# One block for attention and experts: group 0 prepared in the last attention batch, attention's tail done inside expert group 0

### Which function is being tuned?

```python
# attention stage
q, k, v = heads(ln(x) @ q_w.T + q_b) / 4, heads(ln(x) @ k_w.T + k_b), heads(ln(x) @ v_w.T + v_b)
attn = softmax(q @ k.T)
x1 = x + ln(merge(attn @ v) @ out_w.T + out_b)
# expert stage
xf = ln(x1)
scores = sigmoid(l2norm(xf) @ l2norm(gate_w).T)
topk_scores, topk_idx = top_k(scores, 8)
combine = one_hot_sum(topk_idx, topk_scores / sum(topk_scores))
routed = sum_e(combine[:, e] * (silu(xf @ w_gate[e]) * (xf @ w_up[e])) @ w_down[e])
shared = silu(xf @ sw_gate) * (xf @ sw_up) @ sw_down
out = x1 + ln(routed + shared)
```

### What was edited?

Both stages become one block. The expert stage's large buffers are laid over attention's at fixed offsets: the high weights over the input, transposed input, projections and q, k, v weights; the raw weights and, in place, the low weights over the first quarters' stacks; the group's own buffers over the last quarter's stack, the probabilities and the V copies. All 17 experts' raw weights now have a place of their own, so each load waits only for attention to be done with the space.

In the last batch (`last`) the group 0 work is put into given units: the load of x1, its statistics, normalization, squares, transposes, logits, routing and combine weights, the gate's norm and transposes, and loads and splits of experts 0 to 11 (high part ScalarE, low part GpSimd). Experts 12 to 16 are loaded there and split in group 0 (low part VectorE). In group 0 the rest of the last attention batch is done between experts: the last context splits, four output projections (in attention's bank `o_bank`), division, bias, norm and residual; its second half ends in group 1. The product `gated` is written into `h32` in place, and the last division takes the seed and Newton steps of the others instead of VectorE's reciprocal.

The core of the diff:

```diff
+        w_exp = [over(at0, 0, "f_w_hi", [128, ALL_E, WC], F32R), over(at1, 0, "f_w_lo", [128, ALL_E, WC], F32R)]
+        f_w_raw = over(at1, 0, "f_w_raw", [128, ALL_E, WC])
...
+            def load_w(e):
+                if e in (0, 6, 12):
+                    sp.wait_ge(st_ready, 4 * (UNITS * LAST + 16 * (e // 6 + 1)))
+                    sp.wait_ge(pv_done, UNITS * LAST + 16)
...
+            def load_cb(g, e):
+                if e == 0:
+                    wait_apart(sp, E["comb_stored"], 16 * (g + 1), f_passed["sp"])
+                    if g == 0:
+                        sp.wait_ge(st_ready, 4 * UNITS * BATCHES)
...
             def batch(b, first, last, next_last):      # sync engine
                 for s in range(3):
                     gather(b, s)
                     load_shift(b, s + 2)
+                    if last and s == 1:
+                        f_load_x(0)
+                        sp.dma_start(gate_raw[:, :], gate_w).then_inc(E["f_const_loaded"], 16)
+                        for e in range(6):
+                            load_w(e)
...
                 gather(b, 3)
                 load_shift(b, 5)
+                if last:
+                    for e in range(6, EARLY):
+                        load_w(e)
...
                 load_shift(b, 7)
+                if last:
+                    for e in range(EARLY, ALL_E):
+                        load_w(e)
+                    sp.wait_ge(E["xT_ready"], KD)
+                    sp.wait_ge(E["sq_ready"], GC)
+                    f_load_x(1)
                 gather(b, 6)
...
-            gather(BATCHES - 1, 7)
-            load_residual(BATCHES - 1, 0)
-            store_x1(BATCHES - 1, 0)
-            load_residual(BATCHES - 1, 1)
-            store_x1(BATCHES - 1, 1)
-            sp.wait_ge(x1_stored, 16 * (2 * BATCHES + 1))
+            store_comb(0)
+            for e in range(4):
+                load_cb(0, e)
+            gather(LAST, 7)
+            load_residual(LAST, 0)
...
                     maximum(0, 0)                      # tensor engine, batch
+                    if last and u == UNITS - 1:
+                        gu(0, 0, 0, True)
                     pv(U, S, s, kc)
...
+                    if last:
+                        if u in (45, 47):
+                            gate_transposed((u - 45) // 2)
+                        if u in (50, 52):
+                            xt(0, 0, (u - 50) // 2)
+                        if u == 54:
+                            lg(0, 0)
+                        if u == 59:
+                            cbt(0)
...
-            for i in range(4):
-                job("OP", BATCHES - 1, i)
+            gu(0, 0, 1, True)
...
+                    if first and e in (3, 6, 10, 11):
+                        job("OP", LAST, {3: 0, 6: 1, 10: 2, 11: 3}[e], job_bank=o_bank, before=before_o)
+                    down(g, par, e)
...
+                    if last:                           # scalar engine, batch
+                        if u in (21, 23, 25, 27, 29, 31):
+                            weight_hi((u - 21) // 2)
+                        if u in (37, 38, 40, 41, 42, 43):
+                            weight_hi({37: 6, 38: 7, 40: 8, 41: 9, 42: 10, 43: 11}[u])
+                        if u == 22:
+                            gate_squares()
+                        if u in (44, 45, 47, 48):
+                            squares(0, {44: 0, 45: 1, 47: 2, 48: 3}[u])
+                        if u in (46, 48):
+                            gT_hi((u - 46) // 2)
+                        if u in (51, 53):
+                            xt_hi(0, 0, (u - 51) // 2)
+                        if u == 55:
+                            small_logits(0)
+                        if u == 56:
+                            tanh(0)
...
+            def group_0(u):                            # vector engine, last batch
+                if 24 <= u < 28:
+                    ln_stats(0, True, (u - 24,))
+                if 28 <= u < 32:
+                    for n in range(3):
+                        ln_rstd(0, 3 * (u - 28) + n)
+                if 32 <= u < 36:
+                    for n in range(3):
+                        gate_step(3 * (u - 32) + n)
+                if u == 36:
+                    gate_step(12)
+                if u in (47, 49):
+                    gT_lo((u - 47) // 2)
+                if u in (50, 51):
+                    for n in range(6):
+                        norm_step(0, 6 * (u - 50) + n)
+                if u in (52, 54):
+                    xt_lo(0, 0, (u - 52) // 2)
+                if u == 56:
+                    sum_logits(0)
+                    scale_logits(0)
+                if u == 57:
+                    dve.wait_ge(st_ready, 4 * (UNITS * LAST + 48))
+                    for n in range(6):
+                        route_step(0, n)
+                if u == 58:
+                    for n in range(6, ROUTE):
+                        route_step(0, n)
+                if u == 60:
+                    cbt_copy(0)
...
+                    if first and 1 <= e <= ALL_E - EARLY:     # vector engine, expert groups; EARLY = 12
+                        weight_lo(EARLY + e - 1)
+                    if first:
+                        if e in (3, 9):
+                            split_lo(LAST, e // 9, 1)
+                        if e == 3:
+                            sum_recip(LAST, 1, 1)
+                        if e in (12, 13):
+                            for c in range(2):
+                                ln_a_stats(LAST, 0, 2 * (e - 12) + c)
+                        if e == 15:
+                            for c in range(HC):
+                                ln_a_stats(LAST, 1, c)
+                        if e in (14, 16):
+                            for c in range(HC):
+                                ln_a_aggr(LAST, (e - 14) // 2, c)
+                            seed_a(LAST, (e - 14) // 2)
...
+                if last:                               # gpsimd, last batch
+                    for e in range(4):
+                        weight_lo(e)
                 divide(b, 0, 0)
+                if last:
+                    f_norm_x(0)
+                    for e in range(4, 6):
+                        weight_lo(e)
                 divide(b, 1, 0)
                 if not first:
                     residual(b - 1, 1)
+                if last:
+                    for e in range(6, EARLY):
+                        weight_lo(e)
```

More of the change, by code:

```diff
@@ new lines, in both_stages @@
+        fxT.append([over(at2, 28 * K, "f_xT_hi1", [128, KD, GROUP], F32R), over(at2, 32 * K, "f_xT_lo1", [128, KD, GROUP], F32R)])
+        cb = [over(at2, 36 * K + 2 * K * i, f"cb{i}", [128, GROUP]) for i in range(4)]
+        gate_act = [over(at2, 44 * K + 2 * K * i, f"gate_act{i}", [128, GROUP]) for i in range(2)]
+        h32 = [over(at2, 48 * K + 2 * K * i, f"h32_{i}", [128, GROUP]) for i in range(2)]
+        assert at2 + 52 * K == at3 and at3 + 4 * K == at4
+        fx_res = over(at3, 0, "f_x_res", [128, GC, D])
@@ L320, in _, with group @@
                 batch(b, b == 0, b == BATCHES - 1, b == BATCHES - 2)
-            gather(BATCHES - 1, 7)
-            load_residual(BATCHES - 1, 0)
-            store_x1(BATCHES - 1, 0)
-            load_residual(BATCHES - 1, 1)
-            store_x1(BATCHES - 1, 1)
-            sp.wait_ge(x1_stored, 16 * (2 * BATCHES + 1))
+            store_comb(0)
[3 more added lines that the diff above has]
+            load_residual(LAST, 0)
+            def group(g, first, last):
+                for e in range(EXPERTS):
+                    if not (first and e < 4):
+                        load_cb(g, e)
+                    if g == 1 and e == 5:
+                        store_x1(LAST, 0)
+                        load_residual(LAST, 1)
+                    if g == 1 and e == 11:
+                        store_x1(LAST, 1)
+                    if e == 1 and not first:
+                        load_res(g - 1)
+                    if e == 9 and not last:
+                        wait_apart(sp, E["xT_ready"], KD * (g + 2), f_passed["sp"])
+                        wait_apart(sp, E["sq_ready"], GC * (g + 2), f_passed["sp"])
+                        if isinstance(g, int):
+                            if g + 2 < GROUPS:
+                                f_load_x(g + 2)
+                        else:
+                            f_load_x(g + 2)
+                    if e == 12 and not first:
+                        store_out(g - 1)
+                if not last:
+                    store_comb(g + 1)
+            for g in range(GROUPS):
+                group(g, g == 0, g == GROUPS - 1)
+            load_res(GROUPS - 1)
+            store_out(GROUPS - 1)
+            sp.wait_ge(E["out_stored"], 16 * (GROUPS + 1))
         @block.tensor
@@ L412, in job, with take_bank, xt @@
                     last.then_inc(job_ready[kind], 1)
+            READ = {"XT": "xT_read", "LG": "lg_read", "CB": "cbT_read", "GT": "gT_read"}
```

(164 more changed lines are left out.)

895 lines of the change are left out of this document (341 added, 554 removed).

### Where does the old version spend its time?

The page is one execution under the profiler, slowest core; times in us unless marked ns, Lnnn a source line. Parts: engine busy times, 40 slices in busy tenths (PEclk is TensorE's granted clock), DMA queues, the critical chain, the costliest instruction groups (busy, mean ns, idle before and its releaser), DMA issues. The chain is left out here.

```text
span 2942.6 us, 47567 instructions
## 1 busy us (share of the span) xinstructions
PE 2772.4 (94%) x16514; PEld 1689.3 (57%) x16514; DVE 2241.8 (76%) x4691; ACT 1635.6 (56%) x3095; POOL 916.9 (31%) x976
## 2 busy tenths in 40 slices
PE   5999999999999999999999459999999999999997
PEld 3433343343334433433333248888888888888886
DVE  4898999999999999999898156666666666666654
ACT  1477777777777777777777333333333333333332
POOL 4041453533634535336334510111111111111112
PEclk8899999999999999999999679999999999999999
DMA  5213333233134332331331143222322232223222
GB/s 91 48 27 54 63 75 61 60 62 62 44 60 64 78 57 59 63 64 34 55 63 33 31 119 102 80 80 80 79 78 80 80 78 78 80 80 79 78 73 54
DMA packets 136783, 197.39 MB, mean 67 GB/s; under 512 B 22352, under 2 KB 84960, under 8 KB 134496
## 3 DMA queue, kind: packets, MB, share of 16 engines
q1 hardware_dynamic: 136544, 194.36, 30.4%
HBM read 108.81 MB, written 17.30 MB: 43 GB/s over the span
## 5 line engine op out<-in xcount | busy, mean ns | idle before, releaser
L611 DVE TENSOR_REDUCE score_max<-sm_bank 128x1 f32<-128x512 f32 x2048 | 1301.5, 681 | 119.9 <-PE sm_bank L354 116.2
L539 ACT ACTIVATE probs<-st_bank 128x512 f32<-128x512 f32 x2048 | 1088.7, 600 | 337.7 <-PE st_bank L342 336.0
L354 PE MATMUL sm_bank<-qk_stack 64*128 64x512 f32 x2048 | 804.1, 465 | 18.6 <-DMA qk_stack<-qk_stack 10.9
L342 PE MATMUL st_bank<-qk_stack 64*128 64x512 f32 x2048 | 761.6, 453 | 37.9 <-ACT probs L539 31.3
L354 PEld LDWEIGHTS sm_bank<-qk_stack 64*128 64x128 f32 x2048 | 332.6, 187 | 579.6 <-DVE score_max L611 535.4
L364 PE MATMUL o_bank<-probs,v_quad 128*32 128x512 f32 x4096 | 547.1, 606 | 8.4 <-ACT o_sb L519 7.3
L1326 DVE TENSOR_TENSOR gated<-gate_act,u_bank 128x512 f32<-128x512 f32 x256 | 175.9, 687 | 311.5 <-ACT gate_act L1157 311.5
L1157 ACT ACTIVATE gate_act<-g_bank 128x512 f32<-128x512 f32 x272 | 162.5, 597 | 428.2 <-PE u_bank L1063 428.0
L342 PEld LDWEIGHTS st_bank<-qk_stack 64*128 64x128 f32 x2048 | 316.7, 184 | 119.3 <-ACT probs L539 91.7
L1168 ACT ACTIVATE h_hi<-h 128x512 fp32r<-128x512 f32 x272 | 172.0, 632 | 318.7 <-DVE h L1329 284.1
L1077 PE MATMUL y_bank<-f_w_hi,h_hi 128*128 128x256 f32 x1088 | 311.9, 287 | 5.7 <-DVE h_lo L1337 5.6
(11 more groups left out here) (190 smaller groups left out, 3830.2 us busy)
## 6 DMA issues: line engine op xcount, KB each, us to landing
cb<-comb_dram SPq DMA_DIRECT2D x256, 256.0 KB, 3.7
qk_stack<-qk_parts SPq DMA_DIRECT2D x360, 128.0 KB
x_in<-in_x SPq DMA_DIRECT2D x8, 1024.0 KB, 7.2
o_part<-o_sb SPq DMA_DIRECT2D x256, 32.0 KB, 1.9
sum_part<-o_sb SPq DMA_DIRECT2D x256, 32.0 KB, 2.0
x_res<-in_x SPq DMA_DIRECT2D x16, 512.0 KB, 4.0
x<-x_res SPq DMA_DIRECT2D x16, 512.0 KB, 3.1
f_x_in<-x SPq DMA_DIRECT2D x16, 512.0 KB, 3.9
```

The costliest lines, as they stand in the source:

```text
L342: mm(st_bank[tile % RING][:, :], k_stack[q][p][rows, kc * CH:(kc + 1) * CH], q_stack[q][p][rows, f * HALF:(f + 1) * HALF], start=True, sto ...
L354: mm(sm_bank[n % RING][:, :], q_stack[q][p][rows, tok:tok + CH], k_stack[q][p][rows, half * HALF:(half + 1) * HALF], start=True, stop=True ...
L539: nc.scalar.activation(probs[kc % 2][:, j, :], st_bank[(4 * U + j) % RING][:, :], ACT.Exp).then_inc(exp_done, 1)
L611: v.reduce_max(score_max[f][:, HC * (2 * p + e) + c, half:half + 1], sm_bank[n % RING][:, :], AX_X).then_inc(smax_read, 1)
```

### How long did it take before?

| what | before |
|---|---|
| median of 3 runs | 2944.76 us |
| profiled execution, its own time | 2944.34 us |
| its span in the trace | 2942.6 us |
| TensorE busy | 2772.4 us (94%) |
| VectorE busy | 2241.8 us (76%) |
| ScalarE busy | 1635.6 us (56%) |
| GpSimd busy | 916.9 us (31%) |
| granted TensorE clock, mean | 0.973 |

### What did the forecast say?

TensorE was taken to bound the expert stage, VectorE to pace the last attention batch. 87 us lost less 6 leaves 81; less 19 of costs, 62 gained: 2944.8 - 62 = 2883 us, 8 times in 10 between 2868 and 2900.

### Faster or slower?

Change in run time: -2.3%.

The changed kernel takes 2874.19 us (median of 4 runs, 2868.78 to 2881.89) against 2944.71 us for the kernel before in the same comparison. The ratio is 0.9765, 95% interval 0.9741 to 0.9789, a gain of 62 to 76 us. The profiled execution took 2873.4 us, its span is 2871.6 us, 71.0 us less than before, and the mean granted TensorE clock rose from 0.973 to 0.985.

A forecast was written before the change was run, and what follows sets the result against it.

The forecast's parts named there:

- The gap, 87 us: Between last attention matmul (1647.4 us) and unbroken expert products (1746.79 us): 99.4 us less 12.6 us of work, 87 us lost.
- Four output projections on TensorE, 6 us: Work still to be paid on TensorE: four projections of 12 matmuls, 1.4 us each, 6 us, leaving 81 us to gain.
- VectorE's statistics and 25 small steps, 7 us: In the last attention batch, paced by VectorE: new statistics and about 25 steps of 0.18 us cost 7 us, nearly all paid.
- ScalarE's twelve weight splits, 3 us: In the last attention batch: twelve splits of 0.85 us, in order ahead of exponentials TensorE awaits, counted as 3 us of 10.
- The last sixteen units, 4 us by ScalarE: End of the last attention batch, ScalarE near its limit: squares, transposed copies and tanh cost 4 us.
- The start of the first group, 5 us: Start of group 0: combine rows loaded only after the last scores, then the chain to the first down product, cost 5 us.

### Why was the prediction near?

The forecast was 2883 us, a gain of 62; the kernel took 2874.2 us and gained 71. The main cause: TensorE stood still or at thin work for 87 us between the two stages, and the changed kernel leaves 0.6 us of that. Before, the last attention matmul ended at 1647.4 us and the first down product at full clock came at 1746.8 us with 12.6 us of work done by then; after, the same two points are 1665.9 and 1672.1 us with 5.6 us of work between. With attention's tail put back ahead of group 0 the kernel took 2925.5 us, with group 0's preparation put back behind the last batch 2900.3 us, against 2874.2 us with both moved and 2944.7 us with neither. By the ratios to the kernel before (0.9934 and 0.9855) the first of these gained 19 us and the second 43. Both moves are needed, and the two differences, 51 and 26 us, already make up more than the whole gain, which leaves nothing large for the single block as such, if the parts simply add. That is a conclusion and not a measurement: no run had one block with both moves put back. In the 51 us is also the way of the combine weights through DRAM, some 9 us, which in that kernel waited behind the stores of x1.

Point by point:

- **The gap, 87 us.** The prediction counted it from the last attention matmul to the down product at 1746.8 us, less the work done by then, and took it all as removable. That held: 86 us went. Its words that the products ran without a break only from there miss the trace by 5.8 us: TensorE waited for nothing from 1741.0 us on, but ran at half clock at first. The sum stays right, as it takes off the work at its full-clock length.
- **Four output projections on TensorE, 6 us.** They ran at 1.43 us each between experts, 5.7 us.
- **VectorE's statistics and 25 small steps, 7 us.** This term was mis-sized. The new instructions kept VectorE busy about 14 us, and the two stretches of eight units that hold them grew by 5.2 and 6.6 us. The prediction costed a small step at the 0.18 us it takes with GpSimd at rest, but six took 1.11 to 1.73 us and two more 0.35 and 0.90 us, each lasting until a GpSimd instruction on two SBUF operands ended. With 18 of the 24 small steps left out, these two stretches lost 7.5 us, more than twice what 18 steps of 0.16 us are; a part of that may be clock, granted at 1.00 in place of 0.94 over the second of them. The Trainium skill, page "SBUF — State Buffer", section "Who interferes with whom", has VectorE and GpSimd share one pair of SBUF ports as an exclusive lock held for a whole instruction, with VectorE's instructions on two SBUF inputs or in a two-port mode exposed to it. By that rule the traces agree: the ends coincide within 0.03 us, and reductions from PSUM keep their 0.68 us.
- **ScalarE's twelve weight splits, 3 us.** Little of it shows. The eight units with the first two splits and the squares of the gate took 24.9 us against 24.0 before the change; eight with two splits, and the small VectorE steps left out, 23.0 against 22.9; eight with four splits and no chain 23.6 against 23.3. That is at most 1.3 us for eight of the twelve; the other four ran beside VectorE's statistics and were not told apart from them.
- **The last sixteen units, 4 us by ScalarE.** Too small, and for the most part with the wrong cause: the first eight of them took 29.2 us in place of 21.8. TensorE waited 1.4 us within one unit for VectorE's copy of the first gate transpose, in 4 us of which it was busy 2.4, and the granted clock then stood at 0.50 (the level of 1.2 GHz) for about 13 us. With that wait taken away by moving the two transposes one and two units earlier, the clock stayed at 1.00 there, with a shorter fall of some 4 us later, and the eight units took 24.4 us. What the other 2.6 us over the 21.8 are was not taken apart. The last eight units were 0.9 us longer, with 2.8 us of expert work in them.
- **The start of the first group, 5 us.** It cost 0.6 us. The gate and up products of the first expert stand ahead of attention's last matmul, and those of the second and third, 5.6 us, cover the load of the combine rows and the chain to the first down product.

The costs in the last batch were 21.3 - 2.8 = 18.5 us where 14 were forecast, the start 0.6 where 5 were forecast, so these two errors cancelled, by luck: 86.8 - 5.7 - 18.5 - 0.6 = 62.0 us, the forecast's 62. The other 9 us of the 71 between the two profiles it did not have. About 6.2 us go to the experts' own pace: gate, up and down products of an expert take 4.18 us in place of 4.21, and from the first store of group sums to the last, 255 experts, it is 6.8 us less. Its cause stays open, the new places of the buffers or the instruction stream of the one block. The other 2.8 us are a shift of the start of the last batch, such as kernels with an unchanged attention stage show as well. The change of PSUM banks alone made no difference (ratio 0.9999, 0.9990 to 1.0009). Thirty-two bytes of padding ahead of the transposed inputs made the kernel before slower by 6.8 us, through the down products, so places in SBUF do count; what shortens the gate and up products wasn't found.

### What carries over to other kernels?

Between two stages, count the time from the last full-rate matmul of one to the first of the next that runs without a wait and at full clock, and subtract the matmul work done in between: that is what overlap can win, and here nearly all of it went, but only with both sides of the seam moved. Then price what the host stage pays on its pacing engine, and price small VectorE instructions on SBUF operands by the GpSimd instructions on two SBUF operands that run beside them, not by their own length. Look for a wait of TensorE that closes within one unit (transpose, copy, next transpose into the same bank): one or two units of distance were worth 4.8 us here, mostly as clock.

### What did the runs show of the hardware?

- A VectorE instruction on 128x4 elements took 0.15 to 0.17 us alone and 1.11 to 1.27 us beside GpSimd's two-operand instructions of 1.3 us, ending with them; on 16x1 elements it took 0.15 us alone and 1.24 and 1.73 us beside two of 1.8 us.
- In three kernels a halving of the granted clock followed a wait of 1.4 us at the same place. In the changed kernel TensorE was busy 2.40 of the 4 us from 1612 us on, at clock 1.00, and the halving lasted about 13 us though it was then busy 10.00 of 10 us from 1620 us on. Without the wait it was busy 3.42 of the same 4 us and the clock did not fall there; it fell later, for some 4 us, behind sixteen small matmuls (16 and 32 columns), with TensorE busy 3.00 of the 3 us before.
- At full clock, with no idle time, the same 12 down matmuls took 1.41 or 1.43 us, and the same 12 gate and up matmuls 2.80 or 2.75 us, in the kernel before and the changed one. Moving the transposed inputs, the hidden values and the buffers behind them by 32 bytes was enough for the down products: 280 to 283 ns in the rows, and 6.8 us of the whole.
